# Reordering small steps on GpSimd, ScalarE and VectorE around the key, query and shift work of a cross-attention pipeline

**Profile.** One profiled execution on the slowest core, in us unless ns is written; L12 is line 12 of the kernel. 1 busy time (PEld: TensorE's weight loads), 2 busy tenths in 40 slices (PEclk: granted clock), 3 DMA queues, 4 the chain that ended last, 5 costly groups with the idle time before them and its releaser, 6 DMA issues. The chain is left out here.

```text
span 2113.6 us, 41157 instructions
## 1 busy us (share of the span) xinstructions
PE 1939.9 (92%) x12484; PEld 1508.4 (71%) x12485; DVE 1132.4 (54%) x1791; ACT 759.8 (36%) x1503; POOL 1246.8 (59%) x1422
## 2 busy tenths in 40 slices
PE   1899999999999999999999999998617999999999
PEld 1777878778787787877878778785315666678887
DVE  3465655655556565565655656555293333345565
ACT  1144454444444444454444444443221222210000
POOL 3267776777767777677776777766454333232331
PEclk9999999999999999999999999997558999999999
DMA  5746548365483754836548375470264444444553
GB/s 162 186 115 179 154 129 242 101 184 147 133 241 100 187 149 131 239 104 185 151 130 236 101 190 150 129 213 21 81 265 135 143 147 149 139 128 136 174 150 111
DMA packets 167257, 324.80 MB, mean 154 GB/s; under 512 B 20135, under 2 KB 69287, under 8 KB 166839
## 3 DMA queue, kind: packets, MB, share of 16 engines
q1 hardware_dynamic: 154084, 289.83, 48.2%
q0 software_dynamic: 10880, 33.56, 5.8%
q10 hardware_dynamic: 2256, 0.94, 0.2%
HBM read 211.42 MB, written 112.39 MB: 153 GB/s over the span
## 5 line engine op out<-in xcount | busy, mean ns | idle before, releaser
L804 DVE TENSOR_REDUCE neg_max<-score 112x1 f32<-112x750 f32 x512 | 480.4, 938 | 567.6 <-PE score L1065 566.4
L603 ACT ACTIVATE probs_t<-st 125x448 f32<-125x448 f32 x768 | 413.9, 542 | 521.1 <-PE st L1091 518.4
L460 POOL TENSOR_TENSOR acc<-acc,probs_t 125x448 f32<-125x448 f32 x256 | 307.7, 1202 | 66.9 <-ACT probs_t L603 65.5
L1091 PE MATMUL st<-q_stack,k_stack 98*125 98x224 f32 x1536 | 335.2, 301 | 5.6 <-ACT probs_t L603 3.0
L1091 PEld LDWEIGHTS st<-q_stack,k_stack 98*125 98x125 f32 x1536 | 268.6, 192 | 61.0 <-issue 28.0
L462 POOL TENSOR_TENSOR acc<-acc,probs_t 125x448 f32<-125x448 f32 x256 | 294.6, 1151 | 20.1
L1065 PE MATMUL score<-k_stack,q_stack 96*112 96x512 f32 (+1 forms) x1024 | 285.5, 360 | 19.5 <-DVE neg_max L804 10.2
L452 POOL TENSOR_TENSOR acc<-probs_t 125x448 f32<-125x448 f32 x128 | 146.1, 1143 | 170.1 <-PE pv L1117 150.1
L1065 PEld LDWEIGHTS score<-k_stack,q_stack 96*112 96x112 f32 x1024 | 160.4, 179 | 74.0 <-issue 49.2
L1108 PE MATMUL pv<-probs_t,v_sb 125*32 125x224 f32 x3072 | 191.9, 369 | 6.6 <-DVE out_t L827 5.9
L1029 PE MATMUL proj<-ctx_hi,wk_hi 128*128 128x376 f32 (+1 forms) x512 | 184.0, 359 | 9.4 <-POOL ctx_lo L415 9.4
(11 more groups left out here) (198 smaller groups left out, 3173.8 us busy)
## 6 DMA issues: line engine op xcount, KB each, us to landing
k_stack<-k_parts SPq DMA_DIRECT2D x192, 375.0 KB, 6.3
ctx_raw<-in_ctx_t SPq DMA_DIRECT2D x64, 375.0 KB, 9.9
k_parts<-k_hi SPq DMA_DIRECT2D x64, 375.0 KB, 6.7
k_parts<-k_lo SPq DMA_DIRECT2D x64, 375.0 KB, 7.2
y_slots<-y_sb SPq DMA_DIRECT2D x72, 256.0 KB, 2.9
q_stack<-q_parts SPq DMA_DIRECT2D x64, 224.0 KB, 4.0
x_in<-in_x SPq DMA_DIRECT2D x16, 448.0 KB, 9.0
q_parts<-q_hi SPq DMA_DIRECT2D x64, 112.0 KB
```

The source lines that it names most:

```text
L460: nc.gpsimd.tensor_tensor(both, both, tiles(c, p, pair, 0), ALU.add).then_inc(half_added, 1)
L603: act.activation(probs_t[0:KW, (c * PHASES + p) % 2, u % HC, :], st[u % 2][0:KW, 0:2 * L], ACT.Exp)\
L804: nc.vector.tensor_reduce(neg_max[:, h // HC % 2, h % HC, t:t + 1], score[0:QW, 0:S], axis=AX.X, op=ALU.max, negate=True).then_inc(maxed, 1)
L1091: ins = nc.tensor.matmul(st[u % 2][0:KW, k * L:(k + 1) * L], k_stack[0:SHIFTED, h, kt * KW:(kt + 1) * KW], q_stack[0:SHIFTED, h, :], start ...
```

**Starting point.**

| | before |
|---|---|
| time, median of 3 (lowest to highest) | 2114.58 us (2114.35 to 2115.32) |
| profiled execution: time, span | 2115.32 us, 2113.6 us |
| granted TensorE clock, mean | 0.963 |
| busy in 100 to 1420 us of the span (1320 us) | PE 1294.20, VectorE 767.17, ScalarE 618.83, GpSimd 952.57 us |
| busy in the whole span | PE 92%, VectorE 54%, ScalarE 36%, GpSimd 59% |

**Task.**

```python
# x (16,224,512), ctx (16,750,512), ctxb (16,750,32); 16 heads of 32
def xattn(q_x, k_x, v_x, energy_coeffs, Wq, bq, Wk, bk, Wv, bv, Wo, bo):
    Q, K, V = heads(q_x @ Wq + bq), heads(k_x @ Wk + bk), heads(v_x @ Wv + bv)
    scores = einsum('bhqd,bhkd->bhqk', Q, K) / sqrt(32)
    energy = abs(energy_coeffs).mean(-1)
    energy = energy / (energy.max(-1, keepdims=True) + 1e-8)
    gate = (energy > 0.1) * 0.9 + 0.1                  # one factor for each key
    attn = softmax(scores * gate[:, None, None, :])
    return einsum('bhqk,bhkd->bhqd', attn, V).merge_heads() @ Wo + bo
x = x + tanh(g_xattn) * xattn(layernorm(x), ctx, ctx, ctxb, ...)
x = x + tanh(g_ffn) * experts(layernorm(x), ...)       # 2 of 16 routed, and 2 shared
```

**Modification.** It reorders steps within the lists of three engines; no step is added or taken away. GpSimd splits K0a two steps sooner. ScalarE sends the shift rows after tick 9 in place of tick 8, and takes K0a, K0b, K2b and the normalization of the result one to three ticks sooner. VectorE adds the second half of the output projection (`add_result(b, 1)`) behind the maximum of head 10 and no longer ahead of it, gates K0a ahead of the second maximum of head 11, and makes the low part of the first queries ahead of the second maximum of head 12.

```diff
--- before.py
+++ after.py
@@ -497,10 +497,10 @@
                 if not first:
                     norm_factor(2 * b if last else 2 * b + 1, (xn_ready, (b + 1 if last else n + 1) * QT))
                 add_first(b, 1, 1)
+                if not last:
+                    key_low(n, "K0a")
                 add_pair(b, 1, 1, 0)
                 add_pair(b, 1, 1, 1)
-                if not last:
-                    key_low(n, "K0a")
                 add_pair(b, 1, 2, 0)
                 if not last:
                     key_low(n, "K0b")
@@ -653,34 +653,34 @@
                         copy_values(b, 4, b)
                     if u == 5:
                         copy_values(b, 5, b)
-                    if u == 8:
-                        place_shift(b, 1, b)
                     if not last and u in (4, 6, 7, 8):
                         ctx_high(n, (4, 6, 7, 8).index(u), b)
                     if u == 7:
                         shift_high(b, 1, b)
                     if not last and u in (9, 10):
                         normalize(x_in, u - 9, xn_ready, 1 if first else 2 * b)
+                    if u == 9:
+                        place_shift(b, 1, b)
                 for u in range(TICKS):
                     exponential(b, 1, u)
                     if not last and u in (0, 1):
                         if u == 0 and not first:
                             act.wait_ge(cols_stored, b * 16)
                         copy_turned(b, f"XT{u}", u)
+                    if not last and u == 4:
+                        key_high(n, "K0a", b)
                     if not last and u == 6:
                         query_high(n, 0, b)
                     if u == 7:
                         shift_high(b, 2, b)
-                    if not last and u == 7:
-                        key_high(n, "K0a", b)
-                    if u == 8:
+                    if not first and u in (7, 8):
+                        if u == 7:
+                            act.wait_ge(x1_stored, b * 16)
+                        normalize(x_res, u - 7, xn2_ready, 2 * b if last else 2 * b + 1)
+                    if u == 9:
                         place_shift(b, 2, b)
-                    if not first and u in (8, 9):
-                        if u == 8:
-                            act.wait_ge(x1_stored, b * 16)
-                        normalize(x_res, u - 8, xn2_ready, 2 * b if last else 2 * b + 1)
-                    if not last and u == 10:
-                        key_high(n, "K0b", b)
+                        if not last:
+                            key_high(n, "K0b", b)
                 for u in range(TICKS):
                     exponential(b, 2, u)
                     if not last and u == 0:
@@ -693,10 +693,10 @@
                         key_high(n, "K2a", b)
                     if u == 7:
                         shift_high(b, 3, b)
-                    if u == 8:
+                    if not last and u == 8:
+                        key_high(n, "K2b", b)
+                    if u == 9:
                         place_shift(b, 3, b)
-                    if not last and u == 9:
-                        key_high(n, "K2b", b)
                     if not last and u == 10:
                         key_high(n, "K3a", b)
                 for u in range(TICKS):
@@ -705,14 +705,12 @@
                         copy_turned(b, f"YT{u}", u)
                     if not last and u == 1:
                         key_high(n, "K3b", b)
-                    if not last and u == 6:
+                    if not last and u == 7:
                         copy_values(n, 0, b)
-                    if not last and u == 7:
                         shift_high(n, 0, b)
-                    if not last and u == 8:
-                        place_shift(n, 0, b)
                     if not last and u == 9:
                         copy_values(n, 1, b)
+                        place_shift(n, 0, b)
                     if not last and u == 11:
                         copy_values(n, 2, b)
                         copy_values(n, 3, b)
@@ -895,22 +893,22 @@
                 if not last:
                     ctx_remainder(n, 3)
 
+                next_maximum(b, 10, 0)
                 if not first:
                     add_result(b, 1, b - 1)
-                next_maximum(b, 10, 0)
                 next_maximum(b, 10, 1)
                 if not first:
                     result_statistics(b, 2 * b if last else 2 * b + 1, base)
                 next_maximum(b, 11, 0)
+                if not last:
+                    gate_keys(n, "K0a", b)
                 next_maximum(b, 11, 1)
                 normalize_output(b, 0, base, None if first else b)
                 next_maximum(b, 12, 0)
                 if not last:
-                    gate_keys(n, "K0a", b)
+                    query_low(n, 0, b)
                 next_maximum(b, 12, 1)
                 shift_low(b, 2, b)
-                if not last:
-                    query_low(n, 0, b)
                 next_maximum(b, 13, 0)
                 if not last:
                     gate_keys(n, "K0b", b)
```

**After the run.** Run time went up by 0.54%.

The changed kernel takes 2125.03 us (median; 2122.28 to 2125.75) against 2114.15 us for the kernel before on the same chip (2110.85 to 2115.32). The ratio is 1.0054, 95% interval 1.0043 to 1.0066: 9 to 14 us slower. The profiled execution took 2121.81 us, with a span of 2120.1 us and a mean granted clock of 0.965 (before: 2115.32, 2113.6 and 0.963). The instructions are the same 41157.

What follows compares the result with a forecast made beforehand. TensorE, busy 98% of the time over the batches of attention, was taken to bound the kernel. The terms summed as 2114.6 - 18 + 21 + 6 = 2123.6 us, rounded to 2123, range 2102 to 2142.

Steps and rivals of the forecast that it cites:

- the main loss: VectorE's second output add behind the maximum of head 10: K0a's first matmul waits 1.5 us in 14 batches, 21 us lost.
- The first win: Second query projection on TensorE: with `query_low` ahead of a maximum, its 10.3 us of waits for `q_lo` go.
- the second win: Scores of the next head group: most of 9.2 us waiting for reloaded `k_stack` goes, 8 us, as stores and reloads start sooner.
- The second loss: Shift rows sent one tick later, reckoned in the third group: 0.4 us a batch, 6 us lost.
- ScalarE's other moves are off TensorE's path: ScalarE's moves besides the later shift-row sends: no term in the sum.
- The strongest way to the other side: K0a not waiting for the add, or its maximum sooner, and shift rows in time: about 2097 us; faster given 0.22.

**Why the prediction came out right in time, and where its reasons failed.**

**The time and the main loss were right.** I forecast 2123 us and a slower kernel; measured were 2125.03. The main cause is the swap of the second output add and the maximum of head 10 on VectorE. O1, which the add reads, and K0a, the next batch's first key projection, use the same PSUM bank, so TensorE cannot start K0a until the add is done. Behind the maximum, which itself must wait for scores that TensorE has just made, the add ends 1.3 us after TensorE is ready, in 14 batches; from start to start K0a comes 1.53 us later, 21 us in all. With this swap alone the kernel took 2134.02 us against 2111.86 before; with it alone undone in the changed kernel, 2099.03 us. I had put 21 us on it from the durations of the two VectorE steps; 22 were measured, and 24 by the ratios of the two changed kernels to the kernel before beside each (1.0054 and 0.9942). Hardly any of the stop was given back later: with the swap alone the waits for the reloaded keys fell by 2 us.

**The first win was right, but it does not stand by itself.** I forecast that the queries' low part made sooner would end the 10.3 us of waits of the second query projection. It did. But with this step alone the kernel won only 4 us (ratio 0.9982), because the wait for the reloaded keys rose from 9.2 to 18.3 us. I had summed two waits that lie in a row on TensorE as if each could be removed on its own. This is a step of the forecast that failed: the step was to bring 10.3 us and brought 4.

**The reason for the second win was wrong.** I put 8 us on the waits for `k_stack`, which fell indeed from 9.2 to 0.9 us, and gave the earlier query and key steps as the cause. They are not enough: with those steps kept and all the sends of the shift rows put back one tick, 8.4 us of these waits were there again, and with the second group's send alone put back, 10.9. The chain is ScalarE's send (two issues, 1.3 us), its exponential of tick 9, GpSimd's addition that reads it, K0b's low part, its store, its reload. The send one tick later takes it out of the way of that exponential, and the store leaves 0.8 us sooner, in each of 14 batches.

**The second loss, 6 us for the later sends, was near the size of its own wait and had the wrong sign for the step.** Apart from the single wait at the start of the attention, the waits for the shift rows rose from nothing to 8.5 us. But I had looked for them in the third group, where the rows landed in at most 3.0 us and TensorE did not wait; 21 of the 22 lie at the ends of second and fourth groups, where the landing took 4.2 and 5.9 us in the batch looked at. And "ScalarE's other moves are off TensorE's path" missed that ScalarE's issues stand ahead of the work that the key reload waits for, so that the same sends carry the win for the keys. With the swap undone, late sends gave 2099.03 us and early sends 2100.76, no measured difference; with the swap in, early sends were some 5 us slower (1.0078 of the kernel before against 1.0054, intervals that just overlap). So the two errors, a win booked to the wrong step and a loss without its counterpart, cancel. All steps but the swap were to win 12 us by my sum, and together they won 13 (2099.03 against 2111.86). That this part of the sum came out is luck; that of the swap is not.

**The strongest way to the other side** was that K0a does not wait for the add. The trace has it waiting in all 14 batches that have the add in this place.

**Open.** With the add and all the sends put back, `k_stack` costs 9.8 us, and with only the query step moved in the kernel before 18.3, though the stores of the keys start at the same place in the batch. What in the remaining steps makes up for it was not separated. Nor was it why the second group's send alone put back costs 14 us while all four put back cost about 5 (1.0122 and 1.0078 against 1.0054); a kernel with only the second group's send late was not tried. The waits tell part of it: with all four sends put back the shift rows cost 2.5 us and the keys 8.4, with only the second group's 6.3 and 10.9 (each without the wait at the start). Why the rows take 4.2 us at the end of the second group, with the DMA engines 34% busy, is open too.

**What to carry to other kernels.**

When steps of an engine are swapped, list for each which buffer it frees and who takes that buffer next: here a 0.75 us add, moved behind a step that waits for TensorE, stopped TensorE for 1.5 us in 14 of 16 batches. Sum removed waits only after asking which of them lie in a row on the bounding engine: here 9.1 of the 10.3 us won at the first were waited again at the next one, whose own chain had not become shorter. And a DMA issue takes its place in the order of its engine's steps, as ScalarE's two of 1.3 us did here: look at what it holds back, through a second and a third engine, as well as at when its data land.

**What the hardware showed that I had not expected.**

- The same 3.5 KB send took at most 3.0 us from its issue to the use of its data with the DMA engines 42% busy, and 5.9 us with the engines full (share 1.05, 316 GB/s). The busy share is not all of it: with the engines 34% busy it took 4.2 us at the end of another group.
- Two DMA issues on ScalarE, 1.3 us, put ahead of an exponential made a store on SyncE, which waits for GpSimd's work behind that exponential, leave 0.8 us later in each of 14 batches.
- The stop of TensorE cost more than the idle time ahead of its matmuls: 18.3 us by the matmuls' rows, 21.2 us by those of the weight loads, 21 us by the starts of the matmuls around it (2.81 for 1.28 us, 14 times), 22 and 24 us by the times of the two kernels that differ from their neighbours only in it. The Trainium skill (Perfetto Trace Analysis, "Tensor Engine Instruction (MATMUL, LD_WEIGHTS)") says that the end of a TensorE instruction in a profile is estimated and not observed. By that rule idle time that is counted from such an end can be read too short, and the difference between the 18.3 us and the 21 by starts agrees; what the 1 to 3 us up to the measured times are is not shown.
